# Down projection from high and rest parts, with tokens as the moving columns and a turned output

## The diff under test

Chunks 10 to 38 (`IN_PARTS`) take their down projection from high and rest parts: ScalarE rounds the product `hidden` to its high part, GpSimd subtracts that to get the rest, in rings of three buffers, and TensorE makes three passes with the down weights (split once in the same way) as weights and 256 token columns moving. Chunks 0 to 9 and 39 stay in full precision, but as one product with the down weights as weights and 256 columns moving. `wo` is turned in the same way. So the result stands with output features on the partitions; the host lays a turned copy of x beside x, which is loaded over the first copy once the normalisation has read it, and the output is turned back on the host. The ring of `hidden_u` goes from 12 to 8 buffers. The tables of places of all engines are new.

```diff
+IN_PARTS = tuple(n for n in range(CHUNKS, NCH - 1))
+RING = 3
...
-        PB, HU = 8, 12
+        PB, HU = 8, 8
...
+        hidden_parts = [sb(f"hidden_{part}", [P, RING, S], F32R) for part in ("high", "low")]
+        wd_parts = [sb(f"down_{part}", [P, CHUNKS, D], F32R) for part in ("high", "low")]
...
                     dst = v_fill("wo", b)
-                    for t in range(T):
-                        last = mm(dst[:, t * D:(t + 1) * D], out_t[:, t * P:(t + 1) * P], wo, start=True, stop=True)
+                    last = mm(dst[:, 0:S], wo, out_t[:, :], start=True, stop=True)
...
-                    pe.wait_ge(hidden_done, n + 1)
-                    for t in range(T):
-                        last = mm(y_bank[:, t * D:(t + 1) * D], hidden[:, ch, t * P:(t + 1) * P], wd[:, ch, :],
-                                  start=(ch == 0 and t == 0), stop=(ch == CHUNKS - 1), skip_group_check=True)
+                    if n in IN_PARTS:
+                        k = IN_PARTS.index(n)
+                        if k == 0:
+                            pe.wait_ge(down_split, 1)
+                        pe.wait_ge(low_part_done, k + 1)
+                        for i, (w, h) in enumerate(PASSES):
+                            last = mm(y_bank[:, 0:S], wd_parts[w][:, ch, :], hidden_parts[h][:, k % RING, :],
+                                      start=(ch == 0 and i == 0), stop=(ch == CHUNKS - 1 and i == len(PASSES) - 1))
+                    else:
+                        pe.wait_ge(hidden_done, n + 1)
+                        last = mm(y_bank[:, 0:S], wd[:, ch, :], hidden[:, ch, :], start=(ch == 0), stop=(ch == CHUNKS - 1))
                     last.then_inc(down_done, 1)
...
+                elif name == "round_down":
+
+                    act_e.wait_ge(wout_loaded, 16)
+                    act_fn(wd_parts[0][:, :, :], wd, ACT.Copy).then_inc(down_rounded, 1)
+                elif name == "high":
+
+                    (n,) = index
+                    k = IN_PARTS.index(n)
+                    act_e.wait_ge(hidden_done, n + 1)
+                    if k >= RING:
+                        act_e.wait_ge(down_done, IN_PARTS[k - RING] + 1)
+                    act_fn(hidden_parts[0][:, k % RING, :], hidden[:, n % CHUNKS, :], ACT.Copy).then_inc(high_part_done, 1)
...
+                elif name == "split_down":
+
+                    pool.wait_ge(down_rounded, 1)
+                    g.tensor_tensor(wd_parts[1][:, :, :], wd, wd_parts[0][:, :, :].bitcast(F32), ALU.subtract)\
+                        .then_inc(down_split, 1)
+                elif name == "low":
+
+                    (n,) = index
+                    k = IN_PARTS.index(n)
+                    pool.wait_ge(high_part_done, k + 1)
+                    if k >= RING:
+                        pool.wait_ge(down_done, IN_PARTS[k - RING] + 1)
+                    g.tensor_tensor(hidden_parts[1][:, k % RING, :], hidden[:, n % CHUNKS, :],
+                                    hidden_parts[0][:, k % RING, :].bitcast(F32), ALU.subtract).then_inc(low_part_done, 1)
...
-                    dma(tokens(out[b:b + 1]), result[:, :, :].unsqueeze(1)).then_inc(stored, 16)
+                    dma(out[b].rearrange("(p r) d -> p (r d)", p=P), result[:, :, :].rearrange("p t d -> p (t d)"))\
+                        .then_inc(stored, 16)
+                elif name == "load_x_t":
+
+                    (b,) = index
+                    sp.wait_ge(xn_done, T * (b + 1))
+                    dma(xin[:, b, :, :].rearrange("p t d -> p (t d)"), x[B + b].rearrange("(p r) d -> p (r d)", p=P))\
+                        .then_inc(x_t_loaded[b], 16)
```

More of the change, by code:

```diff
@@ L123 @@
 PE_PLACES = {
[L124 to L143, removed]
@@ L144 @@
-    "down": (35, 37, 38, 42, 51, 57, 59, 67, 77, 85, 102, 105, 116, 128, 138, 156, 157, 164, 170, 177, 196, 198,
-            209, 213, 219, 222, 228, 235, 237, 238, 249, 253, 258, 265, 269, 270, 272, 273, 275, 276),
+    "xnT": (4, 12, 37, 56),
+    "rope": (8, 9, 19, 21, 57, 63, 99, 101),
+    "vg": (6, 17, 60, 103),
+    "gates": (52, 125, 200),
+    "gates_b": (25, 27, 44, 22, 35),
+    "max": (45, 74, 91, 124, 150, 166, 198, 238),
+    "pv": (81, 90, 105, 123, 145, 154, 167, 178, 191, 206, 220, 227, 241, 248, 264, 265),
@@ new lines @@
+    "out": (153, 196, 235, 268),
+    "outT": (176, 219, 249, 272),
+    "wo": (182, 244, 270, 275),
+    "main": (65, 66, 70, 71, 77, 80, 83, 85, 88, 92, 95, 100, 102, 107, 109, 113, 115, 119, 122, 131, 135, 137,
+            139, 143, 144, 148, 149, 155, 158, 160, 162, 165, 170, 171, 175, 181, 184, 185, 189, 193, 194, 199,
+            202, 204, 210, 214, 217, 221, 223, 226, 228, 230, 233, 236, 237, 242, 246, 247, 251, 254, 257, 258,
+            260, 263),
+    "scan": (30, 31, 33, 34, 36, 38, 40, 42, 43, 46, 49, 51, 53, 55, 58, 61, 67, 68, 72, 76, 79, 82, 84, 87, 89,
+            93, 97, 104, 106, 108, 111, 114, 117, 120, 121, 127, 128, 133, 134, 138, 141, 142, 146, 147, 152,
+            156, 157, 161, 164, 169, 174, 177, 179, 183, 187, 190, 192, 205, 207, 212, 216, 218, 231, 232),
@@ L146 @@
+    "warm": (0, 1, 2, 3, 5, 7, 13, 14, 18),
+    "up": (10, 11, 15, 16, 20, 23, 24, 26, 28, 29, 32, 48, 54, 64, 69, 78, 86, 94, 112, 118, 126, 129, 136,
+          140, 151, 159, 172, 173, 195, 201, 208, 215, 225, 234, 239, 252, 255, 259, 261, 266),
+    "down": (39, 41, 47, 50, 59, 62, 73, 75, 96, 98, 110, 116, 130, 132, 163, 168, 180, 186, 188, 197, 203, 209,
+            211, 213, 222, 224, 229, 240, 243, 245, 250, 253, 256, 262, 267, 269, 271, 273, 274, 276),
 }
@@ L149 @@
               (B,), "xn": (B,), "parts": (B, (1, 3)), "gap_exp": (B,), "send_gates": (DMA_GATES,), "max": (B,
-              HALVES), "send_shift": (B, HALVES, SHIFT_ON_ACT), "heads_t": (B, PACKS)}
+              HALVES), "send_shift": (B, HALVES, SHIFT_ON_ACT), "heads_t": (B, PACKS), "round_down": (1,),
+              "high": (IN_PARTS,)}
 ACT_PLACES = {
[L152 to L169, removed]
@@ L170 @@
-    "send_shift": (45, 62, 74, 87, 111, 120, 138, 157),
-    "heads_t": (71, 96, 105, 122, 137, 152, 168, 174),
+    "xnT": (4, 13, 40, 48),
+    "vg": (6, 21, 49, 79),
+    "gates": (45, 97, 146),
+    "gates_b": (30, 35, 44, 24, 37),
+    "main": (52, 53, 55, 58, 60, 62, 64, 66, 69, 71, 73, 76, 77, 81, 83, 85, 87, 88, 96, 99, 101, 103, 104, 105,
+            107, 112, 113, 116, 118, 119, 120, 122, 125, 126, 128, 133, 134, 136, 139, 140, 143, 145, 151, 154,
+            155, 158, 160, 165, 166, 168, 171, 172, 173, 177, 181, 182, 185, 186, 191, 192, 194, 195, 197, 200),
@@ new lines @@
+    "outT": (130, 163, 189, 207),
+    "tanh": (10, 11, 18, 19, 22, 25, 27, 29, 33, 34, 36, 42, 47, 51, 56, 61, 68, 75, 86, 89, 95, 98, 102, 111,
+            114, 123, 127, 135, 142, 147, 153, 159, 167, 175, 178, 190, 193, 196, 199, 204),
+    "round": (5, 8, 14, 20, 16),
+    "pad": (0, 2),
+    "moment": (1, 7, 23, 38),
+    "xn": (3, 9, 26, 43),
+    "parts": (12, 15, 28, 32, 54, 59, 84, 91),
+    "gap_exp": (17, 31, 65, 100),
+    "send_gates": (46, 106, 149),
+    "max": (39, 57, 70, 93, 110, 121, 144, 176),
@@ L172 @@
+    "send_shift": (41, 63, 78, 94, 115, 124, 152, 179),
+    "heads_t": (72, 92, 117, 131, 157, 170, 187, 203),
+    "round_down": (50,),
+    "high": (67, 74, 80, 82, 90, 108, 109, 129, 132, 137, 138, 141, 148, 150, 156, 161, 162, 164, 169, 174, 180,
+            183, 184, 188, 198, 201, 202, 205, 206),
 }
@@ L176 @@
 DVE_PLACES = {
[L177 to L191, removed]
@@ L192 @@
-    "parts": (9, 13, 17),
-    "partial": (88, 165, 189, 211),
+    "rope": (8, 9, 25, 33, 68, 73, 103, 105),
+    "max": (58, 81, 96, 121, 140, 152, 175, 192),
+    "out": (143, 171, 190, 207),
+    "wo": (160, 202, 208, 210),
+    "scan": (44, 45, 46, 47, 49, 50, 51, 53, 54, 60, 62, 64, 65, 66, 69, 72, 76, 77, 79, 84, 85, 88, 89, 91, 93,
+            98, 100, 106, 108, 110, 112, 114, 115, 118, 120, 123, 125, 128, 130, 131, 134, 137, 138, 139, 142,
+            146, 147, 148, 151, 155, 157, 158, 159, 161, 162, 165, 167, 176, 178, 179, 181, 184, 188, 189),
@@ new lines @@
+    "split": (4,),
+    "act": (11, 14, 18, 20, 28, 34, 36, 38, 41, 48, 61, 67, 71, 75, 82, 86, 94, 104, 116, 119, 124, 127, 133,
+           141, 149, 153, 156, 163, 172, 174, 180, 182, 185, 191, 193, 197, 199, 201, 204, 206),
+    "hidden_u": (12, 15, 21, 27, 32, 35, 37, 40, 43, 56, 63, 70, 74, 80, 83, 90, 99, 109, 117, 122, 126, 129, 136,
+                145, 150, 154, 166, 169, 173, 177, 183, 186, 187, 195, 196, 198, 200, 203, 205, 209),
+    "norm": (0, 1, 2, 3, 22, 26, 39, 42),
+    "gating": (5, 6, 7, 17, 19, 23, 24, 29, 30, 31, 52, 55, 57, 59, 78, 87, 92, 95, 97, 101, 107, 111, 113, 132,
+              135, 144, 164, 168),
@@ L194 @@
+    "parts": (10, 13, 16),
+    "partial": (102, 170, 194, 211),
 }
 POOL_COUNTS = {"gated": (NCH,), "split": (SPLITS_ON_POOL,), "pad": (PADS_ON_POOL,), "rstd": (B,), "xnT_low":
-               (B,), "parts": (PARTS_ON_POOL, (0, 2, 4))}
```

(44 more changed lines are left out.)

## What the kernel has to compute

```python
x = L0_attn_x                      # (32, 256, 128)
xn = layernorm(x)
# attention: 16 heads of 8, rotary embedding, softmax over 256 keys, output projection wo
attn = softmax(rope(xn @ wq.T) @ rope(xn @ wk.T).T / sqrt(8)) @ (xn @ wv.T) @ wo.T
# experts: 16 of width 64, the top 2 weighted to a sum of 1, and a shared one of width 256
h = silu(xt @ We_gate.T) * (xt @ We_up.T)          # every expert
y = sum over the 2 chosen of score * (h @ We_down.T)
y = y + sigmoid(xt @ Wsg.T) * (silu(xt @ Ws_gate.T) * (xt @ Ws_up.T) @ Ws_down.T)
out = x + attn + y
```

## Where the time went without the edit

| | |
|---|---|
| time, median of 3 | 131.79 us (131.67 to 131.94) |
| profiled execution, its time and its span | 131.74 us, 130.0 us on the slowest core (128.4 to 130.0) |
| TensorE busy, products | 124.4 us, 96% |
| TensorE busy, weight loads (beside the products) | 102.3 us, 79% |
| VectorE busy | 97.5 us, 75% |
| ScalarE busy | 78.6 us, 61% |
| GpSimd busy | 57.3 us, 44% |
| granted TensorE clock | 0.999 to 1.0 of full speed on every core |

### Profiler output for the unedited kernel

One profiled execution on the slowest core, in us unless ns is written; L12 is line 12 of the kernel. 1 busy time (PEld: TensorE's weight loads), 2 busy tenths in 40 slices (PEclk: granted clock), 3 DMA queues, 4 the chain that ended last, 5 costly groups with the idle time before them and its releaser, 6 DMA issues.

```text
span 130.0 us, 3394 instructions; the slowest of 8 cores (128.4 to 130.0 us)
## 1 busy us (share of the span) xinstructions
PE 124.4 (96%) x1182; PEld 102.3 (79%) x1182; DVE 97.5 (75%) x277; ACT 78.6 (61%) x196; POOL 57.3 (44%) x73
## 2 busy tenths in 40 slices
PE   6999699998999999999999999999999999999991
PEld 4789599997878996697969667978769877978791
DVE  6249999668999999988799898598967184450671
ACT  7954867485434587464576764658465657677420
POOL 6643724779996335922855000000992014340440
DMA  3899622814170690425002370086101940010101
GB/s 63 137 278 305 217 77 67 202 28 120 64 166 21 145 216 10 125 61 165 26 8 72 85 192 28 3 230 137 42 11 45 230 96 0 3 40 8 40 1 40
DMA packets 7233, 12.34 MB, mean 95 GB/s; under 512 B 1147, under 2 KB 5425, under 8 KB 6449
## 3 DMA queue, kind: packets, MB, share of 16 engines
q1 hardware_dynamic: 6880, 12.05, 36.4%
q10 hardware_dynamic: 337, 0.09, 0.3%
HBM read 9.91 MB, written 2.15 MB: 93 GB/s over the span
## 4 chain that ended last, share of the span: by engine, by line
PE 83%; DVE 6%; DMA 5%; SPq 2%; issue 1%; ACT 0%; ACTq 0%
PE gu_bank L439 21%; PE y_bank L599 14%; PE pv_bank L543 12%; PE a_bank L508 12%; PE v_bank L518 11%; DMA xin<-x 5%; PE v_bank L439 4%; PE a_bank L497 3%; PE a_bank L477 1%; PE v_bank L572 1%; PE v_bank L555 1%; PE v_bank L527 1%; DVE act L868 1%; DVE gap L778 1%; PE a_bank L563 1%
## 5 line engine op out<-in xcount | busy, mean ns | idle before, releaser
L713 ACT ACTIVATE probs<-a_bank 128x512 f32<-128x512 f32 x64 | 37.3, 596 | 20.0 <-PE a_bank L508 18.7
L965 POOL TENSOR_TENSOR const<-hidden_u,gates_b 128x256 f32<-128x256 f32 x40 | 28.5, 734 | 41.8 <-DMA gates_b<-gates_dram 28.0
L854 DVE TENSOR_REDUCE neg_max<-v_bank 128x2 f32<-128x512 f32 x64 | 42.5, 685 | 4.0 <-PE v_bank L518 3.3
L439 PE MATMUL gu_bank<-xnT_high,weights_high 128*128 128x256 f32 x80 | 25.5, 318 | 1.2 <-DVE hidden_u L876 1.2
L868 DVE SCALAR_TENSOR_TENSOR act<-tanh,gu_bank 128x256 f32<-128x256 f32 x40 | 16.3, 412 | 13.6 <-ACT tanh L734 13.6
L518 PE MATMUL v_bank<-rows 123*128 123x256 bf16 x128 | 23.9, 274 | 0.4 <-DVE neg_max L854 0.4
L599 PE MATMUL y_bank<-const 128*128 128x128 f32 x160 | 23.6, 276 | 0.0
L508 PE MATMUL a_bank<-rows 125*128 125x256 bf16 x128 | 23.6, 274 | 0.0
L439 PE MATMUL gu_bank<-xnT_low,weights_high 128*128 128x256 f32 x80 | 22.5, 282 | 0.0
L439 PE MATMUL gu_bank<-xnT_high,weights_low 128*128 128x256 f32 x80 | 22.4, 281 | 0.0
L734 ACT ACTIVATE tanh<-gu_bank 128x256 f32<-128x256 f32 x40 | 15.1, 380 | 10.9 <-PE gu_bank L439 9.0
(11 more groups left out here) (88 smaller groups left out, 156.3 us busy)
## 6 DMA issues: line engine op xcount, KB each, us to landing
gates_b<-gates_dram SPq DMA_DIRECT2D x6, 576.0 KB, 7.5
const<-consts SPq DMA_DIRECT2D x6, 256.0 KB, 7.3
parts_dram<-parts SPq DMA_DIRECT2D x4, 384.0 KB, 2.8
rows<-parts_dram SPq DMA_DIRECT2D x8, 192.0 KB
rows<-parts_dram SPq DMA_DIRECT2D x4, 256.0 KB
const<-consts SPq DMA_DIRECT2D x1, 704.0 KB, 8.8
rows<-parts_dram SPq DMA_DIRECT2D x4, 128.0 KB
out<-result SPq DMA_DIRECT2D x4, 128.0 KB, 1.7
```

The source lines that it names most:

```text
L439: last = mm(dst, w[i], x_parts[j], start=(n == 0), stop=(n == len(PASSES) - 1))
L713: act_fn(probs[:, s % PB, :, :], src[:, :].rearrange("p (t s) -> p t s", t=T), ACT.Exp, scale=SCALE).then_inc(a_free, 1)
L854: v.tensor_reduce(neg_max[:, half, at, :], src[:, :].rearrange("p (t k) -> p t k", t=T), AX_X, ALU.max, negate=True).then_inc(v_free, 1)
L965: g.tensor_tensor(hidden[:, ch, :], hidden_u[:, n % HU, :], gates_b[b % DEPTH][:, min(ch, PAIRS), :], ALU.mult).then_inc(hidden_done, 1)
```

## Timing with the edit

The edit cost 1.5% of the run time.

The changed kernel took 133.53 us (133.39 to 133.82) against 131.73 us of the kernel before in the same session: 1.0151 times as long, 95% interval 1.0129 to 1.0173, so 1.8 us slower. The profiled execution has a span of 131.6 us on its slowest core.

A forecast was written before the change was run, and what follows sets the result against it. It took TensorE's nearly unbroken work from 31 to 127 us as the bound. Saved work, slower following steps and new stalls summed as -2.6 + 0.4 + 0.3 = -1.9 us, giving 129.9 us, range 129.0 to 131.4 us.

The forecast's parts named there:

- The price of a changed chunk: Down chunk on TensorE: three passes of about 0.12 us, 0.36 us instead of 0.45; 29 chunks save 2.6 us.
- The 0.4 us given back by slower steps behind changed chunks: TensorE steps right behind changed chunks: 0.02 us longer each, up to 0.6 us in all, entered in the sum as 0.4.
- The prices on ScalarE and GpSimd: Added work off TensorE: 29 roundings at 380 ns, 11.0 us; 29 subtractions at 734 ns, 21.3 us; down weights 1.5 and 3.1 us.
- some 0.3 us of new stalls: Waits expected because ScalarE also frees the score banks and VectorE is full from 40 to 60 us: 0.3 us added.
- TensorE's chain of work from 31 to 127 us: Chain of waits almost wholly TensorE work there, so what is saved on TensorE moves the end if nothing else becomes late.
- The strongest rival: Longer chain over ScalarE and GpSimd comes late by over 0.1 us at most of 29 chunks, 3 us; slower overall given 0.11.

## Review

### Why the prediction was wrong

It forecast 129.9 us; the kernel took 133.5 us. The main cause of the measured outcome is the new order of steps that came with the change. It lets TensorE stand idle 3.8 us longer by 82 us, in a stretch where VectorE is full and sets the pace. That is more than the 2.8 us of work that the change takes from TensorE: -2.8 + 3.8 + 0.6 (added idle time behind 82 us) + 0.25 (a longer end) = 1.85 us. TensorE's idle time is worked out from the traces, as the time minus the durations of the steps that it has begun, in the mean of the cores. With the old order put back, and 26 chunks taken from parts, TensorE's idle time by 82 us was 3.0 us less (7.6 instead of 10.6 us) and the kernel 0.4% slower than the one before (132.67 us) instead of 1.5%; three chunks fewer in parts and a `hidden_u` ring of 10 instead of 8 buffers differ besides.

Two things are seen in the new order. By 82 us TensorE has begun 14 down projections instead of 18, and 6 groups of products with the values instead of 7: 2.8 us of work at the old prices that does not fill its waits and stands behind 82 us. And VectorE's short steps on SBUF operands begin inside GpSimd instructions more often and wait for them to end, 4.8 us in all by 82 us against 1.5 us before. The second was partly paid from time in which VectorE had stood idle (3.9 us from 30 to 82 us before, 1.9 us in the changed kernel): by 82 us VectorE is less than 1 us of work behind. How much each of the two costs was not separated.

- **The price of a changed chunk was right.** From 0.45 us, 0.36 us were forecast; the trace shows 0.35 to 0.36 us. 29 x 0.09 = 2.6 us were forecast, and with the eleven full-precision chunks at 0.43 us the down projection takes 2.8 us less. The 0.4 us given back by slower steps behind changed chunks were near enough too: a score group there takes 0.24 us instead of 0.22, and 0.6 us of TensorE's added idle time come in small pieces behind 82 us.
- **The prices on ScalarE and GpSimd were near enough.** Rounding a product takes 416 ns (380 forecast), subtracting 639 ns (734), splitting the down weights 1.3 and 2.4 us (1.5 and 3.1). Both engines had room, as forecast: ScalarE is busy 68% of the span, GpSimd 59%.
- **The step that failed is the term "some 0.3 us of new stalls": it is 3.8 us by 82 us.** The first step, that TensorE's chain of work from 31 to 127 us turns savings into time "as long as nothing else becomes late", failed in that condition. Of the 29 changed chunks 24 or 25 begin behind 82 us, where TensorE's chain is nearly unbroken, so most of the saving stood where it could count. The prediction named VectorE full from 40 to 60 us (busy 19.42 of 20 us), but worked out no price for it, and it put the new tables of places of all engines at nothing. In the changed kernel VectorE is busy 19.31 us from 40 to 60 and 19.11 us from 60 to 80 us. When the steps of the first 41 us were put back in the old order, TensorE's idle time at 30 us was 1.7 us less and the kernel no faster (134.09 us): the lead was in down projections, and VectorE had done the same work.
- **How VectorE's steps are held up.** An instruction of two columns lasted 1.16 us, from inside a GpSimd subtraction to 0.02 us behind its end; the score reductions, which read PSUM, kept their 683 ns. The Trainium skill, SBUF — State Buffer, section Who interferes with whom, states that VectorE's copies, casts and tensor-scalar steps in a two-port mode, and its steps with two SBUF inputs beside a GpSimd instruction that reads SBUF, contend with GpSimd for a shared pair of ports, that whoever comes first holds it for the whole instruction, and that reductions do not contend. The trace agrees in which steps were held up (two-column and four-column casts and tensor-scalar steps, and a product of two SBUF tiles that lasted 2.38 us inside a split of 2.45 us) and in which were not. Nearly all of the 4.8 us stand inside GpSimd instructions that the kernel before has too; the new subtractions hold up 0.2 us.
- **That such waits cost time was shown by adding one.** One GpSimd subtraction in the kernel before, placed so that a single VectorE step lasts 1.8 us longer, made it 0.8 us slower (132.42 us against 131.6 in the same session); the same instruction 12 us later, where VectorE has no such step, made no difference (131.63 us). Without the rounding and the subtractions, which shifts GpSimd's other steps, the changed kernel was 0.65% slower than the kernel before of its session instead of 1.5% (132.86 against 131.95 us), 1.1 us less by the ratios. Its TensorE steps move earlier at two places, by 0.65 and 0.42 us, which is what VectorE steps are shorter there.
- **The strongest rival was right in the direction and wrong in the way.** It was that the parts come late by 0.1 us at most of the 29 chunks, 132.4 us (its own terms add up to about 132.6). In the changed kernel no changed chunk waited for its rest part: worked out from the traces, it lay ready 2.5 us ahead in the median. Where parts were put into the old order of steps, about one chunk a core came late, by some 0.3 us.

What stays open: no run of the changed kernel was without its blocked steps to the end, and none put the four down projections forward. With six gating steps (VectorE's short steps that choose the experts) moved it ran 1.3 to 1.7 us ahead up to 58 us and lost that at one new block (133.50 us). With eight moved VectorE's extra time fell to 2.4 us, and the kernel gained nothing clear of the uncertainty (133.38 us): a copy that had to wait for the moved steps cost TensorE 1.6 us. So it is shown, as far as that comparison goes, that the new order costs TensorE the idle time, and that blocked VectorE steps cost time in both kernels; that the changed kernel would be faster than the one before without the blocks, or with the down projections earlier, is not shown. The parts brought nothing in the old order either (132.67 us against 132.12 us with the turned projections alone), where the loss comes behind 82 us; that, and why the turned projections alone, with 0.6 us less work of TensorE, gain nothing, was not followed up.

### What to carry to other kernels

When TensorE's chain is unbroken, look whether another engine is full in the same stretch before pricing a change there: where that engine sets the pace, a lead of TensorE is worth nothing by itself, and a new order of steps is a term of the sum. Compare how many steps of each kind TensorE has begun by the end of such a stretch; steps put behind it cost their full time. Work added to an idle GpSimd is not free while VectorE is full; count the VectorE steps with SBUF operands that can begin inside it, and price each at what is left of the GpSimd instruction. Cut long GpSimd instructions or keep them away from such steps; and when a step is moved, follow who waits for it.

### What the runs showed of the hardware

- A VectorE step of 128 x 64 elements, 0.22 us alone, lasted 2.38 us when it began 0.15 us after a GpSimd subtraction of 2.45 us, and 2.03 us when it began 0.37 us after one of 2.32 us: both times it ended within 0.1 us of that instruction's end.
- Three passes over split operands with 256 columns take 0.356 us, a full-precision product of the same size 0.43 us, and two full-precision products of 128 columns 0.445 us.
